# The first layer's expert stage started ahead and run further ahead of itself, and the scores' subtraction moved to GpSimd

### What is the reference?

```python
xn = _layernorm(x, axis=-1)
x = x + attn(xn) + ffn(xn)
...
# attn: 16 heads of 8, window of 16 positions
q, k, v = xn @ Wq.T, xn @ Wk.T, xn @ Wv.T
scores = einsum('bshd,bswhd->bhsw', q, kw) / sqrt(hd)
probs = softmax(where(valid, scores, -inf))
out = einsum('bhsw,bswhd->bshd', probs, vw) @ Wo.T
...
# ffn: 16 experts of 512 hidden units, the best 4 of each token
logits = -sum((x - keys)**2) + x @ rw.T + rb
topv, topi = top_k(logits, 4)
w = softmax(topv)
hidden = gelu(x @ w1.T + b1)
exp_out = hidden @ w2.T + b2
fused = sum(w * take(exp_out, topi))
```

### Which lines change?

It works on the first layer in several places.

- Routing: each quarter of the one-hot matrix is made behind its own quarter of the top-k, and PE counts after 2 pairs of projected rows where it was 8.
- Experts: three products "up" run ahead of "down" (one before), with four banks, four hidden buffers, three transposed inputs and six buffers of first matrices (2, 2, 2 and 4 before).
- Attention: the first exponential moves from ahead of the blocks to behind block 14, and the others get new places. The routing weights are computed ahead of `scores(0)`.
- The subtraction of the maximum leaves DVE for GpSimd: for the first four rounds it stands behind the sends of tiles 8, 13, 21 and 29 (`PEAK_AT`), for the rest behind all the sends. `scores(n)` overwrites the maximum only when the subtraction of round n-1 is done.
- The transposes of the dense weights move from block 6 to block 40, and their copy (`keep_dense`) waits for the third subtraction, since `O`, `wdT` and `b2r` now lie in rows of `K`.
- Output: the biases go into the banks ahead, and eight banks are used where it was one.

```diff
--- before.py
+++ after.py
@@ -148,14 +148,16 @@
...
     SCALE = float(HD) ** -0.5
-    NWB = 4
+    NWB, NHID, LEAD = 6, 4, 3
+    UP = (0, 1, 5, 7)
     FAR = 1.0e6
     NPAIR = NS // 2
-    COUNT_AT, EXP_ROW = 8, 13
-    DENSE_AT = 6
-    ATT_AT = (30, 50, 70, 91, 112, 133)
-    EXP_AT = (None, 20, 38, 58, 78, 98, 118, 142)
-    X_AT = 112
+    COUNT_AT, EXP_ROW = 2, 8
+    DENSE_AT = 40
+    ATT_AT = (42, 54, 74, 93, 113, 132)
+    EXP_AT = (14, 29, 48, 68, 87, 107, 126, 143)
+    X_AT, BEHIND = 112, 10
+    PEAK_AT = (8, 13, 21, 29)
     with phase(nc) as new_sem, ExitStack() as c:
...
@@ -164,16 +166,14 @@
...
         S = [sb(f"S{h}", [P, QC, H, W]) for h in range(2)]
-        O = sb("O", [P, QC, D])
         attT = sb("attT", [P, T])
...
         xin = sb("xin", [P, 8, D])
-        xT = sb("xT", [P, 2, 2 * P])
-        hid = sb("hid", [P, 2, F])
+        xT = sb("xT", [P, 3, 2 * P])
+        hid = sb("hid", [P, NHID, F])
         yo = sb("yo", [P, 8, D])
-        wdT = sb("wdT", [P, NT // 4, P])
-        b2r = sb("b2r", [P, 4, D])
+        O, wdT, b2r = K[:, 0:QC], K[:, QC:QC + NT // 4], K[:, QC + NT // 4:2 * QC + NT // 4]
         b1T = sb("b1T", [P, E, FC])
...
@@ -263,7 +263,6 @@
...
             sp.dma_start(b1T[:], io["b1T"].rearrange("p (e c) -> p e c", e=E)).then_inc(w_in, 16)
-            sp.dma_start(b2r[:], io["b2r"].rearrange("p (a d) -> p a d", a=4)).then_inc(w_in, 16)
             sp.wait_ge(zero_ready, 1)
...
@@ -290,19 +289,22 @@
...
                 got[i] = row(i)
-                if i >= 8:
-                    store_y(i - 8, got.pop(i - 8))
+                if i >= BEHIND:
+                    store_y(i - BEHIND, got.pop(i - BEHIND))
                 load_x(i, got[i])
                 if i == X_AT:
+                    sp.wait_ge(s_ready, 4)
+                    sp.dma_start(b2r, io["b2r"].rearrange("p (a d) -> p a d", a=4)).then_inc(b2_in, 16)
                     sp.wait_ge(tiles_sent, NT)
...
                                      x_d[q * CH * P:(q + 1) * CH * P].rearrange("(t p) d -> p t d", p=P)).then_inc(x_back, 16)
-            for i in range(NS - 8, NS):
+            for i in range(NS - BEHIND, NS):
                 store_y(i, got.pop(i))
...
                 sp.wait_ge(stored[g], NS // 8 * 32)
-            sp.wait_ge(w_in, 48)
+            sp.wait_ge(w_in, 32)
+            sp.wait_ge(b2_in, 16)
 
...
@@ -344,6 +346,11 @@
...
 
+            def below_peak(n):
+                pool.wait_ge(peak_ready, n + 1)
+                nc.gpsimd.tensor_tensor(S[n % 2][:], S[n % 2][:], bc(peak[:].unsqueeze(3), [P, QC, H, W]), ALU.subtract
+                                        ).then_inc(s_ready, 1)
+
             for t in range(NT):
...
@@ -351,7 +358,11 @@
...
                     confirm(t - 1)
+                if t in PEAK_AT:
+                    below_peak(PEAK_AT.index(t))
             confirm(NT - 1)
+            for n in range(len(PEAK_AT), NQ):
+                below_peak(n)
 
...
@@ -392,7 +403,7 @@
...
             def count():
-                pe.wait_ge(hot_ready, 1)
+                pe.wait_ge(hot_ready, NCH)
                 for k in range(TOP):
...
@@ -437,7 +448,7 @@
...
                     for g in range(4):
-                        last = nc.tensor.transpose(PA[:, 7, g * P:(g + 1) * P],
+                        last = nc.tensor.transpose(PA[:, 6, g * P:(g + 1) * P],
                                                    dense[:, 16 * n + 4 * g:16 * n + 4 * g + 4].rearrange("p t e -> p (t e)"), ident[:])
...
@@ -451,16 +462,19 @@
...
 
+            def out_bank(g):
+                return (0, 1, 2, 3, 4, 5, 7, 6)[g]
+
+            def bias_out(g):
+                for t in range(4 * g, 4 * g + 4):
+                    nc.tensor.matmul(PA[:, out_bank(g), (t % 4) * D:(t % 4 + 1) * D], wdT[:, g], b2r[:, t % 4],
+                                     start=(t % 4 == 0), stop=False, skip_group_check=True)
+
             def project_out(g):
-                if g == 0:
-                    pe.wait_ge(attT_kept, NQ)
-                    pe.wait_ge(w_in, 48)
-                if g >= 1:
-                    pe.wait_ge(out_added, g)
                 for t in range(4 * g, 4 * g + 4):
-                    at = PA[:, 7, (t % 4) * D:(t % 4 + 1) * D]
-                    nc.tensor.matmul(at, attT[:, t * P:(t + 1) * P], woT[:], start=True, stop=False)
-                    last = nc.tensor.matmul(at, wdT[:, g], b2r[:, t % 4], start=False, stop=True)
+                    last = nc.tensor.matmul(PA[:, out_bank(g), (t % 4) * D:(t % 4 + 1) * D],
+                                            attT[:, t * P:(t + 1) * P], woT[:],
+                                            start=False, stop=(t % 4 == 3), skip_group_check=True)
                 last.then_inc(out_made, 1)
...
@@ -475,11 +489,13 @@
...
                 pe.wait_ge(w1_loaded[j % NWB], (j // NWB + 1) * 16)
-                if j >= 2:
-                    pe.wait_ge(hid_ready, j - 1)
+                if j == 2:
+                    pe.wait_ge(dense_ready, 1)
+                if j >= len(UP):
+                    pe.wait_ge(hid_ready, j - len(UP) + 1)
                 for f in range(FC):
-                    last = nc.tensor.matmul(PA[:, j % 2, f * P:(f + 1) * P], w1s[:, j % NWB, f * P:(f + 1) * P],
-                                            xT[:, j // 2 % 2, (j % 2) * P:(j % 2 + 1) * P], start=True, stop=True)
+                    last = nc.tensor.matmul(PA[:, UP[j % len(UP)], f * P:(f + 1) * P], w1s[:, j % NWB, f * P:(f + 1) * P],
+                                            xT[:, j // 2 % 3, (j % 2) * P:(j % 2 + 1) * P], start=True, stop=True)
                 last.then_inc(up_made, 1)
...
@@ -489,28 +505,42 @@
...
                 for f in range(FC):
-                    last = nc.tensor.matmul(PA[:, 3 + u % 2, (j % 2) * D:(j % 2 + 1) * D], hid[:, j % 2, f * P:(f + 1) * P],
+                    last = nc.tensor.matmul(PA[:, 3 + u % 2, (j % 2) * D:(j % 2 + 1) * D], hid[:, j % NHID, f * P:(f + 1) * P],
                                             w2T[:, bass.ds(e, 1), f * D:(f + 1) * D].rearrange("p o d -> p (o d)"),
...
 
+            def up_ahead(j):
+                if j % 2 == 1 and (j + 3) // 2 < NPAIR:
+                    turn_in((j + 3) // 2)
+                up_product(j)
+
             turn_in(0)
-            up_product(0)
+            turn_in(1)
+            for j in range(LEAD):
+                up_ahead(j)
             pe.wait_ge(w2_in, 64)
             for j in range(NS):
-                if j % 2 == 0 and j // 2 + 1 < NPAIR:
-                    turn_in(j // 2 + 1)
-                if j + 1 < NS:
-                    up_product(j + 1)
+                if j + LEAD < NS:
+                    up_ahead(j + LEAD)
                 down_product(j)
...
                     turn_att(ATT_AT.index(j))
+            pe.wait_ge(w_in, 32)
+            pe.wait_ge(b2_in, 16)
+            pe.wait_ge(hid_ready, NS)
+            pe.wait_ge(y_ready, NPAIR)
+            for g in range(NT // 4 - 1):
+                bias_out(g)
             for n in range(len(ATT_AT), NQ):
                 turn_att(n)
-            for g in range(NT // 4):
+            pe.wait_ge(attT_kept, NQ)
+            for g in range(NT // 4 - 1):
                 project_out(g)
+            bias_out(NT // 4 - 1)
+            project_out(NT // 4 - 1)
 
...
@@ -566,17 +596,17 @@
...
                 if i == EXP_ROW:
-                    act.wait_ge(diff_ready, 1)
+                    act.wait_ge(diff_ready, NCH)
                     nc.scalar.activation(wexp[:], wd, ACT.Exp).then_inc(exp_ready, 1)
-                    act.wait_ge(full_ready, 1)
+                    act.wait_ge(full_ready, NCH)
                     nc.scalar.activation(logits, logits, ACT.Exp).then_inc(full_exp, 1)
-            exponential(0)
             act.wait_ge(table_ready, 1)
...
             def keep_dense():
+                act.wait_ge(s_ready, 3)
                 for n in range(2):
                     act.wait_ge(dense_turned, n + 1)
-                    nc.scalar.copy(wdT[:, 4 * n:4 * n + 4].rearrange("p g q -> p (g q)"), PA[:, 7]).then_inc(dense_kept, 1)
+                    nc.scalar.copy(wdT[:, 4 * n:4 * n + 4].rearrange("p g q -> p (g q)"), PA[:, 6]).then_inc(dense_kept, 1)
 
...
@@ -585,9 +615,9 @@
...
                 act.wait_ge(in_turned, u + 1)
-                if u >= 2:
-                    act.wait_ge(up_made, 2 * u - 2)
-                nc.scalar.copy(xT[:, u % 2], PA[:, 2, 0:2 * P]).then_inc(in_kept, 1)
+                if u >= 3:
+                    act.wait_ge(up_made, 2 * u - 4)
+                nc.scalar.copy(xT[:, u % 3], PA[:, 2, 0:2 * P]).then_inc(in_kept, 1)
 
...
@@ -599,10 +629,10 @@
...
                 act.wait_ge(up_made, j + 1)
-                if j >= 2:
-                    act.wait_ge(down_made, j - 1)
+                if j >= NHID:
+                    act.wait_ge(down_made, j - NHID + 1)
                 for f in range(FC):
```

(48 more changed lines are left out.)

### Where does the old version spend its time?

The page is one execution under the profiler, slowest core; times in us unless marked ns, Lnnn a source line. Parts: engine busy times, 40 slices in busy tenths (PEclk is TensorE's granted clock), DMA queues, the critical chain, the costliest instruction groups (busy, mean ns, idle before and its releaser), DMA issues. The chain is left out here.

```text
span 1016.1 us, 27813 instructions
## 1 busy us (share of the span) xinstructions
PE 768.4 (76%) x9153; PEld 621.7 (61%) x9153; DVE 773.3 (76%) x1362; ACT 538.4 (53%) x1603; POOL 337.8 (33%) x349
## 2 busy tenths in 40 slices
PE   4990798798989868973501489999999994766675
PEld 3870798797889868963400156666666653455554
DVE  7459999997979793425263579989998753799995
ACT  4360576767677747670001267777777752334442
POOL 4048888888740000000036645454551000000000
PEclk9995898989999879995855589999999998899996
DMA  9801576677766575730101111111110000000000
GB/s 313 330 24 55 179 216 195 202 200 198 214 185 191 154 208 143 200 106 1 34 25 45 34 31 44 30 39 32 37 37 12 4 3 1 6 15 16 12 15 21
DMA packets 90556, 96.72 MB, mean 95 GB/s; under 512 B 12658, under 2 KB 63410, under 8 KB 90418
## 3 DMA queue, kind: packets, MB, share of 16 engines
q10 hardware_dynamic: 20736, 37.76, 13.4%
q1 hardware_dynamic: 61490, 40.40, 12.9%
q0 software_dynamic: 8192, 16.79, 5.4%
HBM read 65.54 MB, written 29.36 MB: 93 GB/s over the span
## 5 line engine op out<-in xcount | busy, mean ns | idle before, releaser
L349 POOL DMA_INDIRECT slot_x<-X,slot x128 | 188.3, 1471 | 88.3 <-DVEq L739 46.6
L605 ACT ACTIVATE z_hid<-banks,z_b1T 128x128 f32<-128x128 f32 x576 | 165.2, 372 | 51.1 <-PE banks L481 47.7
L492 PE MATMUL banks<-z_w2T,z_hid 128*128 x1152 | 164.5, 288 | 32.6 <-ACT z_hid L605 31.9
L481 PE MATMUL banks<-z_xT,z_w1s 128*128 128x128 f32 x1152 | 159.0, 283 | 20.9 <-ACT z_xT L590 20.9
L492 PEld LDWEIGHTS banks<-z_w2T,z_hid 128*128 128x128 f32 x1152 | 147.1, 200 | 38.6 <-issue 37.5
L481 PEld LDWEIGHTS banks<-z_xT,z_w1s 128*128 128x128 f32 x1152 | 147.1, 200 | 21.4 <-ACT z_xT L590 21.3
L1076 POOL DMA_INDIRECT a_rows<-slot_y,slot x128 | 121.7, 951 | 56.0 <-issue 35.4
L1295 DVE TENSOR_REDUCE a_mx<-banks 128x4 f32<-128x512 f32 x128 | 79.5, 684 | 27.3 <-PE banks L1109 25.2
L834 DVE TENSOR_TENSOR XN<-z_S,z_V 128x2048 f32<-128x2048 f32 x16 | 36.0, 2288 | 69.0 <-ACT z_S L564 69.0
L1248 ACT ACTIVATE a_PT<-banks 128x512 f32<-128x512 f32 x128 | 66.1, 602 | 20.0 <-PE banks L1129 20.0
L920 POOL MEMSET c_onesb<- 128x128 bf16 x1 | 0.2, 204 | 209.1 <-POOLq L899 209.1
(11 more groups left out here) (271 smaller groups left out, 1750.4 us busy)
## 6 DMA issues: line engine op xcount, KB each, us to landing
z_w1s<-in_w1T ACTq DMA_DIRECT2D x144, 256.0 KB
slot_x<-z_yo SPq DMA_DIRECT2D x18, 512.0 KB, 9.3
z_xin<-slot_x SPq DMA_DIRECT2D x144, 64.0 KB
slot_y<-z_yo SPq DMA_DIRECT2D x144, 64.0 KB
z_w2T<-in_w2T SPq DMA_DIRECT2D x4, 1024.0 KB, 14.4
XN<-in_L_attn_x SPq DMA_DIRECT2D x4, 512.0 KB, 6.1
slot_x<-X,slot POOLq DMA_INDIRECT x128
X<-in_L_attn_x SPq DMA_DIRECT2D x4, 512.0 KB, 7.6
```

Of the source, the lines that this page charges most:

```text
L349: nc.gpsimd.indirect_dma_start(out=slot_x, out_offset=bass.IndirectOffsetOnAxis(ap=slot[:, t, k:k + 1].bitcast(U32), axis=0), in_=X[:, t], ...
L481: last = nc.tensor.matmul(PA[:, j % 2, f * P:(f + 1) * P], w1s[:, j % NWB, f * P:(f + 1) * P], xT[:, j // 2 % 2, (j % 2) * P:(j % 2 + 1) * ...
L492: last = nc.tensor.matmul(PA[:, 3 + u % 2, (j % 2) * D:(j % 2 + 1) * D], hid[:, j % 2, f * P:(f + 1) * P], w2T[:, bass.ds(e, 1), f * D:(f ...
L605: last = nc.scalar.activation(hid[:, j % 2, f * P:(f + 1) * P], PA[:, j % 2, f * P:(f + 1) * P], ACT.Gelu, bias=b1T[:, bass.ds(e, 1), f:f ...
```

### How long did it take before?

| what | before |
|---|---|
| time, median of 3 (lowest to highest) | 1013.21 us (1012.74 to 1014.09) |
| the profiled execution: its time, its span | 1017.77 us, 1016.1 us |
| busy: PE, DVE, ACT, GpSimd | 768.4, 773.3, 538.4, 337.8 us |
| mean granted TensorE clock | 0.886 of full speed |
| PE busy from 120 to 450 us | 288.99 of 330 us |
| DVE busy from 400 to 450 us | 17.39 of 50 us |
| PE busy from 450 to 475 us | 5.80 of 25 us |

### Faster or slower?

New time over old: 1.1689, so slower.

| what | before | after |
|---|---|---|
| time, median (lowest to highest) | 1013.65 us (1012.74 to 1019.02) | 1184.79 us (1180.24 to 1194.63) |
| ratio of after to before, 95% interval | | 1.1689 (1.1601 to 1.1776) |
| profiled span | 1016.1 us | 1178.5 us |
| first product "up" of a block | 104.87 us | 87.30 us |
| attention's last tile transposed (L451, L462) | 470.51 us | 647.98 us |

The kernel became 17% slower, and all but 2 us of it lies in the first layer. The blocks start 17.6 us earlier, and the output product takes 12.6 us where it took 29.6, but between them the blocks and the attention that hangs on them come to their end 177.5 us later.

The account below looks back on a forecast made before the run. The later of two first-layer chains, expert blocks (TensorE, ScalarE) or attention (VectorE), sets the stage's end. Attention ending near 450 rather than 470.5, 12 us at the output and slightly faster blocks gave 40 us gained: 973 us, 942 to 1000.

Parts of the forecast that it names:

- the blocks run at 2.1 us each: First-layer expert blocks: products running ahead hide most exponentials from TensorE, so blocks at 2.1 us each would end near 390.
- The blocks start near 84 us: Start of the expert blocks: moving the first exponential out of the way starts them near 84 us, 20 us gained.
- A round of attention is 40 us of VectorE's time, eight are 322: First-layer attention on VectorE: about 40 us a round, 322 for all eight, ending at 400 without idling.
- The third subtraction near 210 us: GpSimd's queue: tile 21, behind which the third subtraction stands, goes out near 210 us.
- a stall of 30 us at block 40: Dense copy at block 40, reached near 180 us: ScalarE and the blocks stall about 30 us for the third subtraction.
- The other 10 us: Expert blocks: a further stall of some 10 us at tile 8, from the subtraction standing in GpSimd's queue.
- The output product gives back 12 us: Output product: prepared biases and eight banks take about 12 of the 24.1 us of waiting out.
- The sum: Whole kernel: earlier attention end, 12 us at the output and a little from faster blocks, 40 us gained.
- The forecast's way to the slow side: GpSimd sends: slower still, tile 21 only near 260 us, blocks ending at 490, 1022 us; chance of slower 0.09.
- near 450 was forecast: End of first-layer attention: near 450 us rather than 470.5, with the last exponential near 430.

### Why was the prediction wrong?

**The main cause.** The prediction let the blocks run at 2.1 us each because three products run ahead, and so had them end near 390 us, with no wait for a block's rows. This is the step that failed: from the start of the first product to that of the last the blocks took (627.9 - 87.3) / 144 = 3.75 us each, and TensorE waited 191.1 us for rows that had not landed. In the kernel after, SyncE issues the load of block i only behind the store of block i-10. The diff moved both ends of this towards each other: TensorE wants its rows four blocks sooner (three products ahead and two pairs transposed at first), and the copy of a finished pair comes two blocks later, while the distance between store and load grew by only two blocks, from 8 to 10. In the kernel before, the store that a load stands behind was copied out four blocks ahead of TensorE's need; in the kernel after it is copied out in the very turn of the need, behind the copy of the pair transposed just before. So load, transpose, copy in, copy out, store and the next load follow one another in a circle. With that one distance set to 14 the copy is again four blocks ahead; the kernel took 995.38 us instead of 1184.79, and the wait was 17.5 us. With the copies on ScalarE in the other order, and the distance left at 10, it took 1107.19 us. The 2.1 us itself came from no row: the kernel before took 2.42 us a block (104.9 to 454.0 us), and the least that a run showed is 2.21 us (87.2 to 405.4 us), with the distance at 14 and the subtraction back on VectorE.

The diff and the trace before were enough to find this. They had the distance 10, the later copy and the earlier transposes, and SyncE's wait for finished pairs, already 96.3 us in that trace. The prediction looked at how far each engine may run ahead, and not at what the list of the engine that feeds them is ordered by. The Trainium skill, in "Perfetto Trace Analysis", section "Optimization Strategy", says that the same gap repeating on an engine that should be saturated can mean that there are too few buffers for the next tile. Here the gap repeated with eight buffers of rows that stayed eight, and it went when only the order of stores and loads changed; so the runs point to order, and not to room.

**The blocks start near 84 us,** once the first exponential no longer stands ahead of them. Right in kind: 87.3 us, against 104.9 before.

**A round of attention is 40 us of VectorE's time, eight are 322.** Nearly right: the 322 us, taken from the kernel before, still held the eight subtractions that the change takes off VectorE. In the kernel after it worked from 80.4 to 647.9 us with 257.0 us idle for exponentials, some 310 us of work. With the subtractions back on it and the distance at 14 it worked from 80.4 to 425.4 us with 24.8 us idle, 320 us.

**The third subtraction near 210 us, and a stall of 30 us at block 40,** whose copy waits for it. The mechanism and its size were right, but the kernel after hides it: its blocks are so slow that the third subtraction (L351) is done before block 40 asks for the copy (L609), as its timeline shows:

```profile
198.54 3.12 POOL L351 TENSOR_TENSOR z_S<-z_S,z_peak 128x1024 f32<-128x1024 f32 x1
...
242.04 0.59 ACT L609 COPY z_K<-banks 128x512 f32<-128x512 f32 x1 [7.56 <-PE banks L451]
```

With the distance set to 14 it stands in the open: the subtraction came at 206.57 us, and ScalarE waited 30.85 us. The other 10 us, forecast for the first subtraction behind the sends of tile 8, came in neither kernel; with the distance at 14 the second exponential waited 5.23 us for its subtraction. Put back on VectorE, the subtraction made the kernel with distance 14 35.4 us faster; put back in the kernel after, it changed the time by 0.2 us (1184.96 us). A cost can be real and yet measure as nothing while a larger wait covers it.

**The output product gives back 12 us.** Right in kind, under-sized: from the last transpose to the last addition 29.6 us became 12.6, 17 us less.

**The sum.** 40 us gained was forecast, about 171 lost was measured. The forecast's way to the slow side, sends so late that tile 21 goes out near 260 us, was the wrong rival: the subtraction behind tile 21 began at 198.5 us, earlier than the 210 that the forecast itself had. What the rest of the forecast was worth shows with the distance alone set to 14: attention's work ended at 458.8 us, where near 450 was forecast, and the kernel took 995.38 us beside 1015.52 for the kernel before on the same chip: 20.1 us gained, half of the 40. With the subtraction back on VectorE too it took 959.95 us, 5.4% less than before. That this lies near the forecast 973 us speaks for no step of it, for the forecast had the subtraction on GpSimd.

### What carries over to other kernels?

When a loop is made to run further ahead, look for the queue that serves both its inputs and its outputs, and count in loop turns: which output must be finished before the next input may be issued, and when is it finished now. Where that distance is nought, as here, three products ahead and eight buffers of rows do not help, and the loop runs at the latency of the whole circle. And before a moved operation is blamed or praised, put it back both alone and with the largest wait removed; the two answers can differ, here 0.2 us and 35.4 us.

### What did the runs show of the hardware?

A send of GpSimd (L356) that starts while VectorE multiplies two tensors of SBUF (L838) is held until that product is over; one that starts while VectorE sums (L843) is not. The timeline of after (GpSimd and VectorE):

```profile
158.04 0.99 POOL L356 DMA_INDIRECT slot_x<-X,slot  x1 [0.31 <-issue]
158.10 4.42 DVE L838 TENSOR_TENSOR XN<-z_Q,z_K 128x4096 f32<-128x4096 f32 x1
159.34 4.02 POOL L356 DMA_INDIRECT slot_x<-X,slot  x1 [0.31 <-issue]
162.43 4.42 DVE L838 TENSOR_TENSOR z_XT<-z_Q,z_K 128x4096 f32<-128x4096 f32 x1
163.66 4.03 POOL L356 DMA_INDIRECT slot_x<-X,slot  x1 [0.30 <-issue]
166.77 4.41 DVE L843 TENSOR_REDUCE z_S<-XN 128x512 f32<-128x4096 f32 x1
168.00 0.97 POOL L356 DMA_INDIRECT slot_x<-X,slot  x1 [0.30 <-issue]
```

A send ends 0.8 us behind the product that it ran into, and takes 4.0 us instead of 0.97; beside the sum it takes 0.97. The first one, which began 0.06 us ahead of its product, took 0.99. The Trainium skill, in "SBUF — State Buffer", section "Who interferes with whom", says that a VectorE instruction with two SBUF inputs contends with a GpSimd instruction that reads SBUF, and that one with at most one SBUF input, outside two-port modes, does not. The trace agrees with that rule: 4.0 us beside the product of two, 0.97 us beside the sum of one.

The waits also went with a lower TensorE clock. Around one wait for rows of the kernel after, the mean granted clock was 1.00 of full speed, 2.4 GHz, from 596 to 603 us; TensorE then stood still from 603.1 to 608.6 us; and when it worked again, from 608.7 to 612.5 us, the clock was 0.50, 1.2 GHz. Eight products took 1.06 us ahead of the wait and 1.91 us behind it. From the first block to the last, the mean granted clock was 0.85 of full speed in the kernel after, and 0.97 with the distance at 14 and the subtraction on VectorE. The same products and transposes kept TensorE busy for 352.0 us in the one and 288.8 us in the other.
